# Where the next batch's softmax maxima are computed, and when the fourth batch's stack is fetched, in a two-layer attention and expert kernel

### What is the reference?

```python
xn = _layernorm(x)
x = x + _L0_attn_ref(xn, Wq, Wk, Wv, Wo) + _L0_ffn_ref(xn, gate_w, w1, w2, w3, sw1, sw2, sw3)
# attention of layer 0: 32 heads of 8, 8 key heads, rotary, causal
scores = jnp.einsum('bhqd,bhkd->bhqk', q, k) / jnp.sqrt(jnp.float32(HEAD_DIM))
scores = jnp.where(causal[None, None], scores, neg)
probs = jax.nn.softmax(scores.astype(jnp.float32), axis=-1)
out = jnp.einsum('bhqk,bhkd->bhqd', probs, v)
# experts of layer 0
for e in range(N_EXPERTS):
    w_e = jnp.sum(jnp.where(indices == e, weights, 0.0), axis=-1)
    y = y + _swiglu(t, w1[e], w3[e], w2[e]) * w_e[:, None]
```

### Which lines change?

In the first batch's steps, steps 0 to 3 compute no maxima of the second batch and steps 4 to 7 compute two groups each: the first where the one group stood, the second after the transposes of the step before, directly ahead of `hidden` and `scores` (on VectorE: after `normalise` and `values`). TensorE's wait for the second batch's stack moves from ahead of step 0 to ahead of step 4's first group. The later batches keep one group a step. The fourth stack's fetch, which stood behind the first batch's last scores, stands behind the arrival of the second batch's maxima rows.

```diff
--- before.py
+++ after.py
@@ -361,6 +361,12 @@
 
             return not isinstance(s, int) or s >= n
 
+        def ahead(b, g):
+
+            if b + 1 == B:
+                return ()
+            return (2 * g - G0, 2 * g - G0 + 1)[0 if g >= G0 // 2 else 2:] if b == 0 else (g,)
+
         def opens(g, b):
 
             return b > 0 and isinstance(g, int) and g == 0
@@ -466,7 +472,7 @@
                 batch_steps(sp, b, step0)
                 if b == 0:
 
-                    sp.wait_ge(main_done, G0 * 2)
+                    sp.wait_ge(nm_in[1], 16 * PARTS)
                     load_stack(sp, 3)
             store(0, NBLK - 1, RING[0] - 1)
 
@@ -1063,11 +1069,13 @@
                     if follows(s, 1):
                         rows(s + 1)
                     gated(0, s, I0)
-                    if b + 1 < B:
-                        greatest(s + G0, g)
+                    for a in ahead(b, g)[:1]:
+                        greatest((b + 1) * G0 + a, a)
                     if later(s, 1):
                         normalise(s - 1)
                     values(b, s, g, k)
+                    for a in ahead(b, g)[1:]:
+                        greatest((b + 1) * G0 + a, a)
                 return body
 
             rows(0)
@@ -1360,16 +1368,16 @@
                 shared_up(0, SCH0, SI0, range(b * units // B, (b + 1) * units // B))
                 stacks(b)
 
-            def greatest(n, b, g):
+            def greatest(n, b, g, s):
 
 
                 if later(n, 1):
                     pe.wait_ge(max_read, n * 2)
                 q, k = qs[b], ks[b]
                 for t in range(TPB):
-                    if later(n, G0 + 1):
-
-                        pe.wait_ge(exp_done, (n - G0) * 2 + (t - 1))
+                    if s and s * 2 + t > 1:
+
+                        pe.wait_ge(exp_done, s * 2 + (t - 1))
                     for h in range(R0):
                         mm(bank(4 + t)[:, h * P:(h + 1) * P], q[0:STACK, bass.ds(g * R0 + h, 1), t * P:(t + 1) * P].rearrange("p h q -> p (h q)"),
                            k[0:STACK, bass.ds(g, 1), t * P:(t + 1) * P].rearrange("p g k -> p (g k)"), start=h == 0, stop=False)
@@ -1400,9 +1408,9 @@
                     pe.wait_ge(exp_done, s * 2)
                 q, k = qs[b], ks[b]
                 for n, (kt, qt) in enumerate(((0, 0), (0, 1), (1, 1))):
-                    if n < 2 and b + 1 < B:
-
-                        pe.wait_ge(max_read, s * 2 + (2 * G0 + 1 + n))
+                    if n < 2 and ahead(b, g):
+
+                        pe.wait_ge(max_read, ((b + 1) * G0 + ahead(b, g)[-1]) * 2 + 1 + n)
                     if kt == qt:
                         mm(bank(4 + n), identb[:], maskk[:].unsqueeze(1).broadcast_to([P, R0, P]), start=True, stop=False)
                     last = mm(bank(4 + n).rearrange("p (h q) -> p h q", h=R0), k[0:ROWS, bass.ds(g, 1), kt * P:(kt + 1) * P].rearrange("p g k -> p (g k)"),
@@ -1439,7 +1447,7 @@
 
             for i in range(NT):
                 shared_down(0, SCH0, i)
-                greatest(i, 0, i)
+                greatest(i, 0, i, 0)
             maxima(0)
 
 
@@ -1453,13 +1461,17 @@
                     up(0, s, e, I0)
                     if opens(g, b):
                         maxima(b)
-                    if b + 1 < B:
-                        greatest(s + G0, b + 1, g)
+                    for a in ahead(b, g)[:1]:
+                        if b == 0 and a == 0:
+                            pe.wait_ge(stack_in[1], 32 * PARTS)
+                        greatest((b + 1) * G0 + a, b + 1, a, s)
                     if later(s, 1):
                         values(b, s - 1, 1 - k)
                         down(0, s - 1, expert(0, s - 1) if k == 0 else held[0], K0, KC0)
                         turned(s - 1)
                     held[0] = e
+                    for a in ahead(b, g)[1:]:
+                        greatest((b + 1) * G0 + a, b + 1, a, s)
                     hidden(0, s, K0, KC0)
                     scores(s, b, g)
                 return body
@@ -1468,7 +1480,7 @@
             pe.wait_ge(moe_w_in[0], 32)
             rows(0, 0, 0, 0)
             for b in range(B):
-                if b + 1 < B:
+                if 0 < b < B - 1:
                     pe.wait_ge(stack_in[b + 1], 32 * PARTS)
                 batch_steps(pe, b, step0(b))
             down(0, NBLK - 1, held[0], K0, KC0)
```

### What does the profiler show before the change?

The page is one execution under the profiler, slowest core; times in us unless marked ns, Lnnn a source line. Parts: engine busy times, 40 slices in busy tenths (PEclk is TensorE's granted clock), DMA queues, the critical chain, the costliest instruction groups (busy, mean ns, idle before and its releaser), DMA issues.

```text
span 540.7 us, 8266 instructions
## 1 busy us (share of the span) xinstructions
PE 414.6 (77%) x2728; PEld 270.4 (50%) x2728; DVE 340.0 (63%) x817; ACT 179.0 (33%) x415; POOL 146.9 (27%) x149
## 2 busy tenths in 40 slices
PE   3977889128999299999999996588577666666794
PEld 2633457015666166666666655344343444444562
DVE  4567848304566055665563324785776899999935
ACT  2242420003444134444445552122134444444310
POOL 2237100100000000000000006700560677777674
PEclk9997899658999599999999999587699999999998
DMA  8973766650113401111111105391121233444264
GB/s 292 432 320 133 158 165 133 127 120 32 51 40 81 91 32 48 41 44 50 50 42 53 50 30 184 89 404 53 58 98 39 68 97 100 108 108 103 74 180 142
DMA packets 53827, 61.10 MB, mean 113 GB/s; under 512 B 21505, under 2 KB 49538, under 8 KB 53026
## 3 DMA queue, kind: packets, MB, share of 16 engines
q1 hardware_dynamic: 49577, 51.26, 32.0%
q0 software_dynamic: 3072, 8.39, 4.7%
q10 hardware_dynamic: 1136, 0.92, 0.6%
HBM read 39.51 MB, written 20.84 MB: 112 GB/s over the span
## 4 chain that ended last, share of the span: by engine, by line
PE 45%; DVE 16%; DMA 12%; POOL 11%; issue 9%; ACT 3%; SPq 3%; ACTq 1%; POOLq 0%; DVEq 0%
PE ps L1325 7%; PE ps L1340 6%; PE ps L1248 5%; POOL stack L546 5%; PE ps L1425 4%; DMA xg<-xg_scratch 4%; PE ps L1408 4%; PE ps L1274 4%; POOL big L573 3%; DMA k_parts<-xg 3%; PE ps L1407 3%; DVE xnb L1197 2%; DMA xnb<-nmT 2%; DVE dots L1191 2%; PE ps L1374 2%
## 5 line engine op out<-in xcount | busy, mean ns | idle before, releaser
L546 POOL DMA_INDIRECT stack<-yg_scratch,slot x32 | 31.0, 970 | 239.5 <-DMA yg_scratch<-yb 230.7
L1325 PE MATMUL ps<-wreg,xgT 128*128 x256 | 80.6, 439 | 0.6 <-ACT xgT L792 0.6
L945 DVE COPY xgT<-ps 128x256 f32<-128x256 f32 x32 | 13.6, 424 | 92.2 <-PE ps L1325 91.4
L1340 PE MATMUL ps<-wreg,hT 88*128 (+1 forms) x192 | 55.8, 400 | 2.0 <-ACT hT L787 0.5
L573 POOL TENSOR_TENSOR big<-wreg 128x384 f32<-128x384 f32 x32 | 41.2, 1290 | 37.6 <-DVE dots L1191 20.9
L1325 PEld LDWEIGHTS ps<-wreg,xgT 128*128 128x128 f32 x256 | 45.1, 196 | 10.2 <-issue 2.3
L539 POOL DMA_INDIRECT xg_scratch<-xnb,slot x32 | 33.5, 1047 | 49.4 <-DVE slot L901 40.2
L1332 PE MATMUL ps<-const,hh 128*88 128x128 f32 (+1 forms) x96 | 22.9, 294 | 27.7 <-DVE hh L956 27.2
L1318 PE MATMUL ps<-const,xg 128*128 128x128 f32 x128 | 25.5, 282 | 22.7 <-issue 17.9
L1274 PE MATMUL ps<-xnb,front 128*128 128x512 f32 (+1 forms) x80 | 38.0, 625 | 2.5 <-DVE wreg L933 2.5
L1010 DVE TENSOR_REDUCE nm<-ps 128x4 f32<-128x1024 f32 x32 | 38.9, 1217 | 0.4 <-PE ps L1381 0.4
(11 more groups left out here) (186 smaller groups left out, 819.9 us busy)
## 6 DMA issues: line engine op xcount, KB each, us to landing
xg<-xg_scratch SPq DMA_DIRECT2D x64, 128.0 KB, 2.2
yg_scratch<-yb SPq DMA_DIRECT2D x64, 128.0 KB, 1.7
wreg<-in_w_in SPq DMA_DIRECT2D x1, 5632.0 KB
xg_scratch<-yb SPq DMA_DIRECT2D x1, 4096.0 KB, 19.1
wreg<-in_w_in SPq DMA_DIRECT2D x1, 4096.0 KB, 12.4
wreg<-in_w_out SPq DMA_DIRECT2D x1, 2816.0 KB
stack<-q_parts SPq DMA_DIRECT2D x6, 384.0 KB
wreg<-in_w_out SPq DMA_DIRECT2D x1, 2048.0 KB, 16.9
```

Of the source, the lines that this page charges most:

```text
L546: nc.gpsimd.indirect_dma_start(out=results[:, i, k, :], out_offset=None, in_=yg_dram[l], in_offset=bass.IndirectOffsetOnAxis(ap=slot[l][:, ...
L1325: last = mm(bank(1, 2 * width), xgT[:, c, :], w_in[l][:, bass.ds(e, 1), c, :].rearrange("p e n -> p (e n)"), start=c == 0, stop=c == DC - 1)
L1340: last = mm(bank(3, D), hT[0:kp, k, :], w_out[l][:, bass.ds(e, 1), k, :].rearrange("p e n -> p (e n)"), start=k == 0, stop=k == kc - 1)
```

### How long did it take before?

| | before |
|---|---|
| median of 3 runs (lowest to highest) | 540.45 us (536.06 to 549.89) |
| the profiled execution's time; its span | 542.45 us; 540.7 us |
| mean granted TensorE clock | 0.917 |
| PE, DVE, ACT, POOL busy share | 77%, 63%, 33%, 27% |

### Faster or slower?

New time over old: 1.0394, so slower.

| | before | after |
|---|---|---|
| median (lowest to highest) | 541.23 us (536.06 to 549.89, 4 runs) | 561.2 us (557.35 to 563.32, 4 runs) |
| profiled execution's time; span | 542.45 us; 540.7 us | 557.35 us; 555.5 us |
| mean granted TensorE clock | 0.917 | 0.899 |
| layer 0 ends (last result store issued) | 323.84 us | 332.80 us |
| layer 1, its code unchanged (from that store to its own last) | 187.8 us | 193.8 us |

Slower: the ratio is 1.0394, 95% interval 1.0286 to 1.0502. The time lies above the range given, 538 to 555 us. Some 9 us of the 14.8 between the two spans lie in layer 0, 6 us in layer 1.

A forecast was written before the change was run, and what follows sets the result against it. The prediction took TensorE to bound the first layer's steps. Its terms, +1 (half clock), -3.2 and +7.6 (maxima groups) and +1.5 us (row block), summed to +6.9 us, 547.4 us; 8 in 10 between 538 and 555.

The forecast's parts named there:

- The start: Before step 1 of layer 0: step 0 runs earlier, but step 1 still opens with row block 2; gain 0.
- The steps: Layer 0, first batch: steps 1 to 3 lose a maxima group each, -3.2 us; steps 4 to 7 gain one, +7.6 us.
- The 1 us for the clock: At layer 0's start: TensorE, idle until then, comes back at half clock, costing some 1 us.
- The batch's turn: Steps 8 to 9: 9.7 us saved on maxima row copies return as a row-block wait ending about 1.5 us later.
- The rival: Batch's change, steps 8 to 9: fetch drains faster started alone, row block lands unnoticed, 9.7 us kept, 536 us; no separate chance.

### Why was the prediction wrong?

The kernel is 3.9% slower (561.2 against 541.2 us), for a forecast of 547.4 us and a range up to 555. The main cause is a wait moved and not removed: the fourth batch's stack is fetched by six transfers issued in one go on the queue that also brings the experts' row blocks. The change starts this fetch about 5 us later in the second batch's first step (step 8), and the row block of step 9, issued right behind it, comes later by nearly as much. With the fetch moved alone the kernel took 553.99 us (ratio 1.025); with the six transfers spread over six steps and the rest of the change kept it took 537.3 us (ratio 0.996 to before, where the change has 1.039). The second cause is the doubled maxima groups of steps 4 to 7: alone they gave a ratio of 1.014. The two ratios multiply to 1.039. Only a part of this is traced: with the fetch moved alone, 6.1 us of some 13 lie in layer 0 and 1.9 in layer 1, and the rest is in no profile. What the loss in layer 1 comes from stays open.

- **The start, forecast: step 1 still opens when its row block arrives, gain 0.** Right in the main. Step 1's up-projection starts at 126.2 and 129.0 us in two profiles of the changed kernel, at 128.1, 129.2 and 130.3 us in three of the kernel before: 1.6 us earlier on average. Step 0 ran 17 us earlier and gained nothing more.
- **The steps, forecast: three steps save 1.08 us each, four lose 1.9 us each, 1 us for TensorE's return at half clock, +5.4 us together.** The sum was right, in part by luck. Steps 2 and 3 take 5.0 and 4.8 us in place of 6.0 and 5.9; steps 4 to 7 take 8.1, 8.0, 8.2 and 8.0 us in place of 5.9 to 6.1, so 2.1 each. The 1 us for the clock did not come: the up-projection behind the stand takes 2.35 us in the changed kernel and took 2.31 before, since TensorE stood there before as well. The two misses cancel, and steps 1 to 7 together are 5.5 us longer in the first pair of profiles (48.4 against 42.9), 4.8 us over all the profiles. The mechanism was seen too: the scores wait 0.5 us in each of the four steps for VectorE to read the second group.
- **The batch's turn, forecast: the 9.7 us saved on the copies of the maxima rows come back as a wait for the row block, which ends 1.5 us later than now.** The mechanism was right and the term was too small: it measured 4.8 us. The row copies fell from 11.85 to 2.19 us, a wait of 15.4 us for the row block came in, and the turn takes 22.6 us where it took 17.8. The fetch's first transfer was issued as step 8 began before (170.93 us) and 5.4 us into step 8 after (179.98 us), and 4.8 of these 5.4 us reach the row block. The forecast had a later start of some 5 us and the same length of the fetch, but let only 1.5 us through. The trace of the kernel before had no room for that: the row block landed at 187.4 us, and TensorE took it up at 188.3.
- **The rival, that the fetch drains faster when started alone and keeps the 9.7 us, 536 us.** It did not happen: the row block took 12.9 us to land behind the fetch before and 13.1 after.
- **Left out: that anything changes outside layer 0, a term put at nothing without a reason.** This is the step that failed most. Layer 1 took 193.8 and 194.9 us in two profiles of the changed kernel and 187.8, 188.5 and 188.3 us in three of the kernel before, with the same instructions. The granted clock in the 35 us of its routing and projections was 0.65 in place of 0.72 to 0.74; none of five projections there ran at the full clock in the changed kernel, two of five in two of the profiles before.

Averaged over the profiles, the changed kernel's layer 0 takes 199.2 us against 188.2 from step 1 to the last step, +11.0; step 1 starts 1.6 us earlier, and layer 1 adds 6.1. That is 15.5 us, and the spans are 15.4 us apart (557.6 against 542.2). The two ratios of the changed kernel, 1.0394 and 1.0345, stand for 21 and 19 us, so 3 to 6 us of the loss are in no profile.

What is not settled is why layer 1 gets less clock. The changed instructions are not needed for it: the kernel before with nothing but a pause of TensorE in layer 0 had a layer 1 of 192.2 us, and with nothing but the fetch moved 190.1. It is not simply a later end of layer 0: with the doubled groups alone, which end it 3 to 5 us later, layer 1 took 184.5 and 188.4 us; with the fetch spread, which ends it 8 us earlier, 191.7; and with the fetch spread and a pause that ends it 19 us later than that, 189.3. Chance is not ruled out either: the kernel before took from 536 to 555.45 us, at the longest with a mean granted clock of 0.897, where the ten executions of the changed kernel had 0.891 to 0.903, and its three profiles are all of executions between 542 and 546 us. The Trainium skill, in "TensorE: Matmul & The Clock Gate", under "What's actually happening", warns that the number of matmuls that run at the lower clock at a kernel's start varies from run to run. In the later stage looked at here the time of layer 1 varied by 0.7 us over three profiles of the kernel before, by 3.9 us over two of the kernel with the doubled groups alone, and by 10 us over all kernels.

That the row block waits because the whole fetch stands ahead of it in one piece is shown by the spread fetch. The Trainium skill says in "DMA: Bandwidth & Descriptors", under "Queues, rings and completion order", that each DMA engine takes the descriptors of a ring in order. The traces agree with that, with a landing time of 2.2 us for a row block alone and 13.1 us for one that was issued 0.7 us after the sixth transfer, but they do not single it out: the copies of the maxima rows, on ScalarE's queue, took 6.0 to 11.8 us beside the fetch and 2.1 to 2.2 ahead of it.

### What carries over to other kernels?

When a transfer is moved so that it no longer delays one consumer, look at what is issued behind it on the same queue, when that lands now and when it is needed: all of the later start beyond that slack, here 0.9 us, passes to it. Look also at what other queues bring meanwhile. Cutting the fetch into pieces that fit between the small loads brought the batch's turn to 6.7 us, where it took 17.8 before the fetch was moved and 22.6 with it moved as a whole. A delay on TensorE need not cost its length: a pause of 9.7 us made its two steps 12.7 us longer, as TensorE worked at half clock behind it, and the kernel some 18 us slower by its ratio of 1.033; in the kernel with the fetch spread, a delay of 20.3 us in layer 0 cost some 17.6. A sum of durations from one stage can miss by several us either way.

### What did the runs show of the hardware?

- Behind a pause of 9.7 us the next step took 8.6 us in place of 5.9, its up-projection 2.35 us in place of 1.19; behind a pause of 17.7 us it took 8.3 us, so the longer gap did not cost more of this.
- The granted clock in a sparsely filled stage (PE busy 27 to 28 of 35 us), layer 1's routing and projections, was 0.72 to 0.74 in all three profiles of the kernel before and 0.65 in both of the kernel after; other kernels with the same code in that stage had 0.65 (only the fetch moved) to 0.79 (only the maxima groups doubled).
- The fetch of 1.4 MB in six transfers held the row block behind it for 13.06 us on the chain, in two kernels to the hundredth, where a row block alone lands in 2.2 us. It also held three small copies of 16 KB on another queue, which took 6.0, 9.2 and 11.8 us to land in place of 2.1 to 2.2. Behind a single transfer of 384 KB a row block took 4.3 to 4.5 us, behind one of 96 KB 2.9 to 3.1.
